# Reordering the couples of fields in a pairwise bilinear kernel, and moving its x loads to the stores' queue

### Which function is being tuned?

```python
# x: (4096, 24, 64) float32; W: (276, 64, 64) float32, one matrix for each pair of fields i < j
xi = x[:, i_idx, :]
xj = x[:, j_idx, :]
return jnp.einsum('bpe,pef->bpf', xi, W) * xj      # out: (4096, 276, 64) float32
```

### What was edited?

The order of the couples becomes 0, 11, 1, 10, 2, 9, 3, 8, 4, 5, 6, 7. Four groups of three transposes stand behind couples 11, 10, 9 and 8, where groups of eight and four stood behind couples 11 and 10. The last two store chunks swap places, the weights are loaded in the new order, and SP issues the loads of x for tiles 1 and later: those of tiles 1 to 7 at the start, and then one behind each tile's stores. ACT keeps the load of tile 0.

```diff
-W_ORDER = [0, 1, 2, 3, 11, 10, 9, 8, 7, 6, 5, 4]
+W_ORDER = [0, 11, 1, 10, 2, 9, 3, 8, 4, 5, 6, 7]
...
-    CHUNKS = [(0, 4), (4, 8), (16, F - 1), (12, 16), (8, 12)]
+    CHUNKS = [(0, 4), (4, 8), (16, F - 1), (8, 12), (12, 16)]
...
-    FIRST_CHUNKS = [[(0, 2), (2, 4)], [(4, 6), (6, 8)], [(16, F - 1)], [(14, 16), (12, 14)], [(10, 12), (8, 10)]]
-    W_PARTS = [(0,), (1,), (2,), (3,), (11, 10, 9, 8), (7, 6), (5, 4)]
-    AHEAD = {first_step[11]: (1, 0, (0, 8)), first_step[10]: (1, BANK, (8, 12))}
+    FIRST_CHUNKS = [[(0, 2), (2, 4)], [(4, 6), (6, 8)], [(16, F - 1)], [(8, 10), (10, 12)], [(12, 14), (14, 16)]]
+    W_PARTS = [(0,), (11, 1), (10, 2), (9, 3), (8, 4), (5, 6), (7,)]
+    AHEAD = {first_step[11]: (1, 0, (0, 3)), first_step[10]: (1, BANK, (3, 6)),
+             first_step[9]: (1, BANK, (6, 9)), first_step[8]: (1, BANK, (9, 12))}
...
         def groups_before(tile):
-            return (tile - 1) * 2 + len(OWN)
-        AHEAD_LOADS = X_BUFFERS - 1
+            return (tile - 1) * len(AHEAD) + len(OWN)
...
         @block.sync
+            def load_x(tile):
+                sp.dma_start(x_sb[tile % X_BUFFERS][:], x_tiles[tile]).then_inc(x_loaded[tile % X_BUFFERS], 16)
             for n, couples in enumerate(W_PARTS):
...
+                if n == 1:
+                    load_x(1)
+            for t in range(2, X_BUFFERS):
+                load_x(t)
             def store(tile, buf, loads, first, left):
...
+                if tile + X_BUFFERS < TILES:
+                    load_x(tile + X_BUFFERS)
...
         @block.scalar
-            def load_x(tile, buf):
-                act.dma_start(x_sb[buf][:], x_tiles[tile]).then_inc(x_loaded[buf], 16)
...
-                    for t in range(1, AHEAD_LOADS):
-                        load_x(t, t)
-                if left >= AHEAD_LOADS:
-                    if not first:
-                        act.wait_ge(scaled, tile * PRODUCTS)
-                    load_x(tile + AHEAD_LOADS, (buf + AHEAD_LOADS) % X_BUFFERS)
...
-                        pe.wait_ge(xt_ready, groups_before(tile) + 2)
+                        pe.wait_ge(xt_ready, groups_before(tile) + len(AHEAD))
```

More of the change, by code:

```diff
@@ L53, in pairwise_bilinear @@
     products_to = [sum(1 for p in products if p[0] < s) for s in range(STEPS + 1)]
-    CHUNKS = [(0, 4), (4, 8), (16, F - 1), (12, 16), (8, 12)]
+    CHUNKS = [(0, 4), (4, 8), (16, F - 1), (8, 12), (12, 16)]
     chunk_first = [min(first_step[i // 2] for i in range(*c)) for c in CHUNKS]
-    chunk_last = chunk_first[1:] + [STEPS]
-    FIRST_CHUNKS = [[(0, 2), (2, 4)], [(4, 6), (6, 8)], [(16, F - 1)], [(14, 16), (12, 14)], [(10, 12), (8, 10)]]
-    W_PARTS = [(0,), (1,), (2,), (3,), (11, 10, 9, 8), (7, 6), (5, 4)]
-    AHEAD = {first_step[11]: (1, 0, (0, 8)), first_step[10]: (1, BANK, (8, 12))}
+    FIRST_CHUNKS = [[(0, 2), (2, 4)], [(4, 6), (6, 8)], [(16, F - 1)], [(8, 10), (10, 12)], [(12, 14), (14, 16)]]
+    W_PARTS = [(0,), (11, 1), (10, 2), (9, 3), (8, 4), (5, 6), (7,)]
+    AHEAD = {first_step[11]: (1, 0, (0, 3)), first_step[10]: (1, BANK, (3, 6)),
+             first_step[9]: (1, BANK, (6, 9)), first_step[8]: (1, BANK, (9, 12))}
     def pair_cols(i0, i1):
```

### What did one profiled run look like?

The page is one execution under the profiler, slowest core; times in us unless marked ns, Lnnn a source line. Parts: engine busy times, 40 slices in busy tenths (PEclk is TensorE's granted clock), DMA queues, the critical chain, the costliest instruction groups (busy, mean ns, idle before and its releaser), DMA issues.

```text
span 772.7 us, 8850 instructions
## 1 busy us (share of the span) xinstructions
PE 675.2 (87%) x3648; PEld 343.9 (45%) x3648; DVE 677.9 (88%) x992; ACT 52.6 (7%) x66; POOL 0.7 (0%) x6
## 2 busy tenths in 40 slices
PE   5898889998899988889988989888989888999884
PEld 3444444444444444444444444444444444444441
DVE  3888988888988889988899888889888899888994
ACT  1000000000000000000000000000000000000000
POOL 0000000000000000000000000000000000000000
PEclk9999999999999999999999999999999999999998
DMA  9999999999999999999999999999999999999988
GB/s 363 411 430 433 422 424 431 430 424 431 420 421 429 426 426 421 424 424 429 425 423 423 417 420 425 421 414 415 416 423 423 404 405 385 416 380 381 387 375 360
DMA packets 29417, 319.87 MB, mean 414 GB/s; under 512 B 3265, under 2 KB 3265, under 8 KB 12993
## 3 DMA queue, kind: packets, MB, share of 16 engines
q1 hardware_dynamic: 24624, 294.14, 90.5%
q10 hardware_dynamic: 4752, 25.17, 8.0%
HBM read 29.88 MB, written 289.41 MB: 413 GB/s over the span
## 4 chain that ended last, share of the span: by engine, by line
DVE 51%; DMA 27%; PE 18%; issue 2%; DVEq 0%; ACT 0%
DVE out_sb L257 51%; DMA out_dram<-out_sb 27%; PE slot L197 15%; PE slot L179 3%; DMA x_sb<-x_dram 1%; ACT xt_sb L143 0%; DVEq L251 0%; DVEq L72 0%
## 5 line engine op out<-in xcount | busy, mean ns | idle before, releaser
L257 DVE TENSOR_TENSOR out_sb<-slot,x_sb 128x704 f32<-128x704 f32 (+14 forms) x992 | 677.9, 743 | 86.1 <-PE slot L197 80.3
L197 PE MATMUL slot<-w_sb,xt_sb 64*128 64x288 f32 (+11 forms) x3264 | 624.7, 484 | 80.7 <-DVE out_sb L257 59.6
L197 PEld LDWEIGHTS slot<-w_sb,xt_sb 64*128 64x128 f32 x3264 | 302.2, 186 | 401.3 <-DVE out_sb L257 324.6
L143 ACT COPY xt_sb<-slot 128x512 f32<-128x512 f32 x65 | 51.3, 789 | 677.6 <-PE slot L179 674.7
L179 PE MATMUL slot<-identity,x_sb 128*128 128x128 f32 x384 | 57.0, 286 | 6.0 <-DMA x_sb<-x_dram 6.0
L179 PEld LDWEIGHTS slot<-identity,x_sb 128*128 128x128 f32 x384 | 41.7, 143 | 15.9 <-issue 13.8
L143 ACT ACT_TABLE_LOAD x1 | 1.3, 1283 | 1.7 <-PEq L280 1.7
L171 POOL TENSOR_SCALAR_AFFINE_SELECT identity<-identity 128x128 f32<-128x128 f32 x1 | 0.3, 293 | 0.2 <-POOL identity L169 0.2
L169 POOL MEMSET identity<- 128x128 f32 x1 | 0.2, 205 | 0.3 <-POOLq L280 0.3
L280 POOL MEMSET const-bfloat16-1.0<- 128x1 bf16 x1 | 0.1, 101 | 0.0
L280 POOL MEMSET const-uint8-127<- 128x1 uint8 x1 | 0.1, 101 | 0.0
## 6 DMA issues: line engine op xcount, KB each, us to landing
out_dram<-out_sb SPq DMA_DIRECT2D x31, 2752.0 KB, 16.8
out_dram<-out_sb SPq DMA_DIRECT2D x31, 2240.0 KB, 17.1
out_dram<-out_sb SPq DMA_DIRECT2D x31, 1728.0 KB, 16.3
out_dram<-out_sb SPq DMA_DIRECT2D x31, 1216.0 KB, 16.3
out_dram<-out_sb SPq DMA_DIRECT2D x32, 896.0 KB, 16.4
x_sb<-x_dram ACTq DMA_DIRECT2D x31, 768.0 KB, 11.1
out_dram<-out_sb SPq DMA_DIRECT2D x1, 1440.0 KB, 10.1
out_dram<-out_sb SPq DMA_DIRECT2D x1, 1312.0 KB, 12.1
```

The source lines that it names most:

```text
L143: nc.scalar.copy(xt_sb[buf][:, m0:m1].rearrange("p m b -> p (m b)"), slots[slot][:, at:at + (m1 - m0) * P]).then_inc(xt_ready, 1)
L197: done = nc.tensor.matmul(*half[b], start=True, stop=True)
L257: nc.vector.tensor_tensor(out_sb[:, o:o + jn * E].rearrange("p (k c) -> p k c", k=banks), slot[:, 0:banks, 0:width], x_sb[buf][:, xj:xj + ...
```

### What were the times without the change?

| | before |
|---|---|
| time, median of 3 runs | 775.11 us (774.76 to 776.05) |
| profiled execution: time / span | 774.58 us / 772.7 us |
| PE busy | 675.2 us (87%) |
| DVE busy | 677.9 us (88%) |
| ACT busy | 52.6 us (7%) |
| moved by DMA | 319.87 MB, mean 414 GB/s |
| chain that ended last | DVE 51%, DMA 27%, PE 18%, issue 2% |

### What did the forecast say?

The prediction took the loop of PE and DVE to bound the kernel: 775 us, plus 56 us for 31 tiles each 1.8 us longer, minus 1 us for the last store, gave 830 us, range 806 to 850.

### Did it help?

The kernel now needs 10.4% more time.

The changed kernel takes 855.85 us (median of 4 runs, 854.15 to 857.32), against 774.93 us for the kernel before, measured beside it: a ratio of 1.1044, with a 95% interval of 1.1023 to 1.1066. It is 81 us slower.

A forecast was written before the change was run, and what follows sets the result against it.

The forecast's parts named there:

- 4.0 us against 2.2: DVE's idle time per tile: 4.0 us forecast for the new order, 2.2 us in the kernel before.
- net +1.8 us a tile: Growth of each tile from DVE's added idle time, x 31 = +56 us.
- The sum: Forecast total: 775 us before, +56 us for longer tiles, -1 us for the last store, giving 830 us.
- hide behind a big product: Three transposes on PE take 0.43 us during DVE's big product, so the old idle times of 0.76 and 0.89 us go.
- the short products: DVE's products of small couples 11, 10, 9 and 8, put at 0.21, 0.6, 0.9 and 1.1 us.
- The smaller last store: At the kernel's end, the last store shrinks from 1728 to 1216 KB, giving -1 us.
- The loads in the stores' queue: Loads ahead of the first stores may cost 1 or 2 us at the start, and little later.
- The tile of 23.42 us: Steady-state tile of the kernel before, from chain starts at 389.65 and 436.54 us, two tiles apart.

### Why was the prediction right about the direction and short on the size?

**What slowed the kernel.** The new order puts a small couple in front of four big steps, and DVE stands idle for the matmuls of each. The kernel's PSUM slots hold two steps, so a step's matmuls start only when DVE has finished the step two before; behind a small couple DVE then idles for the big step's matmuls, less its own short product. The chain of the changed kernel holds these matmuls whole, 1.48, 1.37, 1.25 and 1.83 us in a tile at full clock. A tile grew from 23.42 to 25.73 us, and 2.31 us times 31 are 71.6 of the 81 us. With the order alone changed, and the loads of x left to ACT, the kernel took 858.5 us; with the matmuls of just those four steps cut short, it fell from 855.85 to 792.2 us, and each idle time shrank by what its matmuls had.

**The mechanism was forecast rightly.** The prediction named these four idle times, ahead of couples 1, 2, 3 and 4, and one between tiles, as 1.4, 0.9, 0.5, 0.9 and 0.3 us; they measured 1.42, 1.06, 0.60, 1.26 and 0.50 us.

**The step that failed is the size of DVE's idle time: "4.0 us against 2.2", net +1.8 us a tile.** The idle times measured 4.84 us. DVE's counted busy time fell by 0.27 us a tile, so that the tile grew by 2.31 us. The sum is short by 0.5 us a tile or 16 us in all, the largest part of the 26 us by which the forecast of 830 us missed the measured 855.85 us. The largest single error is ahead of couple 4, 0.9 us against 1.26. The prediction had each group of three transposes take 0.43 us and "hide behind a big product"; a group takes 0.48 us, and behind couple 8 it lies whole on the chain. Without any transposes the idle time there fell from 1.26 to 1.03 us. The idle times ahead of couples 2, 3 and 0 were each set 0.1 to 0.2 us low. For couples 2 and 3 a part of that is the short products, put at 0.6 and 0.9 us, which took 0.55 and 0.81 us; for couple 0 the prediction gave no working. Such small errors count 31 times.

**A cost that was not in the sum: the clock.** Seven times in the changed kernel, always right behind couple 11, where PE has new gaps, its granted clock falls to half for about 3 us; the excess is 6.6 us. In the kernel before it never fell ahead of the last matmul. With the 71.6 us of the longer tile this makes 78 of the 81 us. The rest is in the last tile, which is 2.6 us longer at full clock too, and which the sum times 31 left out.

**Smaller terms.** The smaller last store was to give 1 us and gave 0.3: from DVE's last product to the end of the span it is 8.7 us before and 8.4 us after. The loads in the stores' queue were put at 1 or 2 us at the start, which the sum left out: in the old order they cost 4.2 us (778.7 against 774.5 us), in the new order they gained 2.6 us over ACT's loads, which came 4.28 us late for the transposes of tile 1. On stores the prediction held: DVE waits 1.5 us for them in the changed kernel, and they land in 6.7 to 9.1 us instead of 16.3 to 17.1 us. The DMA engines were full before, from 240 to 440 us at 424 GB/s, and moved 380 GB/s in the same stretch after; nothing could use the room. The tile of 23.42 us was worked out from two starts that give 23.45 us; most tiles of the kernel before do take 23.42 to 23.45 us, so no harm came of it.

### What carries over to other kernels?

With two buffers between a producer and a consumer, it pays to reckon with pairs of neighbours: in these runs each cost about the larger of the later step's production and the earlier step's consumption. So a small step between two big ones opens a gap as long as the next step's matmuls less the small step's own product and plus a short hand-over, each time it occurs. Here the gap was 1.42 us for matmuls of 1.48 us behind the smallest couple, and 0.60 us for matmuls of 1.25 us behind a larger one. That points to an order in which sizes change gradually; of such orders only the one before was run. The Trainium skill, under "Perfetto Trace Analysis", section "Optimization Strategy", says that interleaving regimes with different bottlenecks may improve performance; here no run shows a gain, and interleaving big and small steps cost 81 us with a buffer of two steps between the engines. Whether a deeper buffer would turn this round was not tried.

### What did the runs show of the hardware that was not expected?

Taking work from PE can lengthen a kernel through its clock. Without the transposes for later tiles, and ScalarE's copies of them, the changed kernel took 870.0 instead of 855.85 us, with a mean granted clock of 0.938 instead of 0.983, though its tiles at full clock were shorter (25.56 against 25.73 us). In the kernel before, whose PE idle times are 0.2 to 0.5 us in the big steps, the mean was 0.996, and the clock fell only behind the last matmul. In the changed kernel, with PE gaps of about 0.7 to 1.1 us around couple 11, the clock fell from 2.4 to 1.2 GHz seven times, each time at that place. The Trainium skill, under "TensorE: Matmul & The Clock Gate", section "A second HAM failure mode: psum-queue depth-cycling", describes such a swing between half and full clock when PE idles briefly between groups of matmuls while cycling through PSUM; the windows of the changed kernel and of the one without transposes agree. The same page, in "Part 4: PE-mode transpose", says that transposes do not count as PE activity in the same way as matmuls. Here the clock held better with the float32 transposes than without; whether they count as activity themselves, or the shorter gaps that they leave do it, no run separates.
